# Layer-norm epsilon as a third statistics triple, two small products moved, and 512-column dummy products in a Perceiver kernel

### Which function is being tuned?

```python
def _layernorm(x, axis=-1, eps=1e-05):
    m = jnp.mean(x, axis=axis, keepdims=True)
    v = jnp.var(x, axis=axis, keepdims=True)
    return (x - m) / jnp.sqrt(v + eps)

x = x + xattn0(_layernorm(x), ctx_1024, mask)     # norm 0: 16 heads over 6272 keys
x = x + attn0(_layernorm(x))                      # norm 1: causal self attention
x = x + ffn0(_layernorm(x))                       # norm 2: router and 8 experts
x = x + xattn1(_layernorm(x), ctx_1024, mask)     # norm 3: 6272 keys again, then 64
x = x + attn1(_layernorm(x))                      # norm 4: delta rule, FIR branches, gate
x = x + ffn1(_layernorm(x))                       # norm 5: quantised feed-forward
```

### What does the change do?

The epsilon becomes a third triple of the statistics tile: its first two values are 0 and its third is D times epsilon, written once by GpSimd at the start. `bn_aggr` then reads three triples instead of two, signals GpSimd itself, and the instruction that added epsilon is gone with the wait ahead of it. The one-row product that opens the accumulation in bank 2 moves from behind norm 4 to ahead of it; norm 4's dummies go to bank 1, and behind its transpose there is one dummy instead of two. The product that sums the squares moves from ahead of expert 0 to behind it. The dummies of `stay_dense` have 512 columns instead of 256, and 20 and 1 of them take the places of 40 and 2.

```diff
+        stats9 = sb("stats9", [P, 9])
+        stats6 = stats9[:, 0:6]
-        veps = sb("veps", [P, 1])
...
         def norm_dve(dve, seq, i):
             rows = slice(0, P if i < 4 else S)
             seq(dve.bn_stats(stats6[rows], x[rows]))
-            seq(dve.bn_aggr(mv[rows], stats6[rows]))
-            dve.tensor_scalar(veps[rows], mv[rows, 1:2], LN_EPS, None, ALU.add).then_inc(sem("ln_var"), 1)
+            if i == 0:
+                dve.wait_ge(sem("zeroed"), 1)
+            dve.bn_aggr(mv[rows], stats9[rows]).then_inc(sem("ln_var"), 1)
             dve.wait_ge(sem("ln_rstd"), i + 1)
...
-            pool.tensor_tensor(rstd[rows], veps[rows], pows[rows, 0:1], ALU.pow).then_inc(sem("ln_rstd"), 1)
+            pool.tensor_tensor(rstd[rows], mv[rows, 1:2], pows[rows, 0:1], ALU.pow).then_inc(sem("ln_rstd"), 1)
...
         def stay_dense(pe, bank, k):
             for _ in range(k):
-                pe.matmul(ps[:, bank, 0:2 * P], ident.bitcast(F16)[:, 0:P], ident.bitcast(F16), start=True, stop=True)
+                pe.matmul(ps[:, bank, :], ident.bitcast(F16)[:, 0:P], cst[:, 0:2 * P].bitcast(F16), start=True, stop=True)
...
         def norm_pe(pe, i):
             if i:
-                stay_warm(pe, 2, WARM[i])
+                stay_warm(pe, 1 if i == 4 else 2, WARM[i])
...
-            if i < 5:
+            if i < 4:
                 stay_warm(pe, 2, 2 if i else 1)
+            if i == 4:
+                stay_warm(pe, 1, 1)
...
+            gate_up(0)
             pe.wait_ge(sem("squares"), 3)
             pe.matmul(ps[:, 1, 2 * D:2 * D + 3], C("ones"), squares[:, 2:5], start=True, stop=True)
-            for e in range(4):
+            for e in range(1, 4):
                 gate_up(e)
...
-            norm_pe(pe, 4)
             pe.matmul(ps[:, 2, 0:2 * S], C("ones", slice(0, 1)), C("tiny", slice(0, 1)).broadcast_to([1, 2 * S]),
                       start=True, stop=False)
+            norm_pe(pe, 4)
             pe.wait_ge(sem("ln_xnT"), 5)
             pe.wait_ge(sem("d_convw"), 1)
...
-            stay_dense(pe, 0, 40)
+            stay_dense(pe, 0, 20)
             pe.wait_ge(sem("d_mixed"), 1)
...
-            stay_dense(pe, 0, 2)
+            stay_dense(pe, 0, 1)
...
+            pool.memset(stats9[:, 6:8], 0.0)
+            pool.memset(stats9[:, 8:9], D * LN_EPS)
             pool.memset(zero[:], 0.0).then_inc(sem("zeroed"), 1)
...
-            seq(dve.bn_stats(stats6[:], paired))
-            seq(dve.bn_aggr(mv[:], stats6[:]))
-            dve.tensor_scalar(veps[:], mv[:, 1:2], LN_EPS, None, ALU.add).then_inc(sem("ln_var"), 1)
+            seq(dve.bn_stats(stats6, paired))
+            dve.bn_aggr(mv[:], stats9[:]).then_inc(sem("ln_var"), 1)
+            dve.wait_ge(sem("ln_var"), 2)
             dve.tensor_scalar(xn[:], paired, mv[:, 0:1], None, ALU.subtract).then_inc(sem("ln_xn"), 1)
```

More of the change, by code:

```diff
@@ L207, in late @@
             return v.rearrange("p (a b) -> p a b", a=shape[0]) if len(shape) > 1 else v
-        stats6 = sb("stats6", [P, 6])
+        stats9 = sb("stats9", [P, 9])
+        stats6 = stats9[:, 0:6]
         mv = sb("mv", [P, 2])
-        veps = sb("veps", [P, 1])
         half_r = sb("half_r", [P, 2])
```

### What did one profiled run look like?

How to read it: one execution, slowest core, us unless ns; L and a number is a source line. 1 busy time by engine, 2 the same in 40 slices (tenths; PEclk the granted TensorE clock), 3 DMA queues, 4 the chain that set the end, 5 groups by cost and what they waited for, 6 DMA issues and landing times.

```text
span 408.0 us, 11595 instructions
## 1 busy us (share of the span) xinstructions
PE 383.0 (94%) x4632; PEld 297.0 (73%) x4632; DVE 292.7 (72%) x762; ACT 287.8 (71%) x568; POOL 223.9 (55%) x163
## 2 busy tenths in 40 slices
PE   6988999999998999988989999999999999999995
PEld 3446777777777778867966777777777779878874
DVE  2788888888876777666767767987887777553544
ACT  3477888888787887646429998889988987444240
POOL 2497989999974655001006897877887661030000
PEclk9899999999999999998999999999999999999999
DMA  8899998989999998990004999999999999700000
GB/s 306 322 253 158 209 178 140 180 144 208 230 173 227 231 173 139 345 396 7 3 2 76 185 207 211 188 193 192 195 187 193 188 203 178 289 2 3 3 2 3
DMA packets 188390, 68.56 MB, mean 168 GB/s; under 512 B 183200, under 2 KB 183984, under 8 KB 187440
## 3 DMA queue, kind: packets, MB, share of 16 engines
q1 hardware_dynamic: 188048, 66.77, 81.6%
q10 hardware_dynamic: 288, 1.05, 0.7%
HBM read 21.90 MB, written 0.03 MB: 54 GB/s over the span
## 4 chain that ended last, share of the span: by engine, by line
PE 45%; DVE 23%; ACT 8%; DMA 8%; issue 7%; POOL 7%; SPq 1%; POOLq 0%; DVEq 0%; ACTq 0%
PE ps L521 16%; PE ps L489 13%; DVE probs L628 10%; DMA probsT<-halves 6%; POOL halves L591 4%; ACT probs L558 3%; DVE probsT L657 3%; PE ps L501 2%; PE ps L1096 2%; DMA moe<-in_ctxT 2%; ACT halves L565 2%; DVE U L646 2%; PE ps L763 1%; DVE halves L591 1%; PE ps L1203 1%
## 5 line engine op out<-in xcount | busy, mean ns | idle before, releaser
L591 POOL TENSOR_TENSOR halves<-probs,halves 128x896 f16<-128x896 f32 x75 | 141.7, 1893 | 60.8 <-ACT halves L565 59.5
L521 PE MATMUL ps<-ctxN,probsT 128*128 128x128 f16 x2352 | 149.0, 219 | 3.1 <-DMA probsT<-halves 2.5
L521 PEld LDWEIGHTS ps<-ctxN,probsT 128*128 128x128 f16 x2352 | 139.5, 98 | 16.7 <-issue 4.8
L489 PE MATMUL ps<-ctxT_parts,GT_parts 128*128 128x512 f16 (+1 forms) x660 | 143.0, 353 | 7.0 <-DVE negmax L628 6.8
L558 ACT ACTIVATE probs<-probs,shifted 128x896 f32<-128x896 f32 x112 | 115.7, 1033 | 7.3 <-DVE shifted L633 7.3
L489 PEld LDWEIGHTS ps<-ctxT_parts,GT_parts 128*128 128x128 f16 x660 | 59.4, 98 | 56.6 <-DVE negmax L628 9.3
L565 ACT CAST halves<-probs 128x896 f16<-128x896 f32 x93 | 86.0, 925 | 0.0
L646 DVE SCALAR_TENSOR_TENSOR U<-U,alpha,ps 128x128 f32<-128x128 f32 x112 | 38.6, 345 | 49.9 <-PE ps L521 49.5
L628 DVE CUSTOM_DVE_ANT_0 probs<-ps,zero,negmax 128x896 f32<-128x896 f32 x56 | 67.5, 1205 | 2.0 <-POOL halves L591 1.6
L628 DVE CUSTOM_DVE_ANT_0 probs<-ps,maskb,negmax 128x896 f32<-128x896 f32 x56 | 67.5, 1205 | 1.6 <-issue 0.7
L555 ACT ACTIVATE alpha<-negmax 128x1 f32<-128x1 f32 x96 | 28.4, 296 | 37.5 <-DVE negmax L628 36.1
(11 more groups left out here) (367 smaller groups left out, 383.4 us busy)
## 6 DMA issues: line engine op xcount, KB each, us to landing
moe<-in_ctxT SPq DMA_DIRECT2D x7, 448.0 KB, 7.6
moe<-in_mask SPq DMA_DIRECT2D x6, 448.0 KB, 10.2
moe<-in_gateT SPq DMA_DIRECT2D x2, 1024.0 KB, 9.2
moe<-in_upT SPq DMA_DIRECT2D x2, 1024.0 KB, 10.9
moe<-in_downT SPq DMA_DIRECT2D x2, 1024.0 KB, 12.4
moe<-in_fir_long SPq DMA_DIRECT2D x1, 2048.0 KB, 10.1
probsT<-halves SPq DMA_TRANSPOSE x93, 4.7
wv<-in_wv SPq DMA_DIRECT2D x2, 512.0 KB, 6.8
```

What stands on the lines that cost most here:

```text
L489: ins = pe.matmul(ps[:, 2 * b + h, 0:width], GT_parts[:, g_part, r * P:(r + 1) * P], ctxT_parts[:, keys:keys + width], start=(g_part == 0 ...
L521: ins = pe.matmul(ps[:, bank, 0:D], probsT_parts[:, b, p_part, k * P:(k + 1) * P], ctxN_parts[:, at:at + D], start=(p_part == 0 and c_part ...
L591: eng.tensor_tensor(halves_of(L, n)[:, 1, :], probs[:, n % BUFS, :], halves_of(L, n)[:, 0, :], ALU.subtract).then_inc(lower_of(L, n)[0], 1)
```

### What were the times without the change?

| what | us |
|---|---|
| median of 3 runs | 410.98 |
| the profiled execution's own time | 409.92 |
| its span in the trace | 408.0 |
| PE busy (94%) | 383.0 |
| DVE busy (72%) | 292.7 |
| ACT busy (71%) | 287.8 |
| POOL busy (55%) | 223.9 |

### What happened to the run time?

Change in run time: -0.41%.

The changed kernel took 409.22 us, the median of 22 runs (408.03 to 412.43). The kernel before took 411.0 us in 22 runs of the same series (409.6 to 413.11). The ratio is 0.9959, with a 95% interval of 0.9945 to 0.9973, so the change takes between 1.1 and 2.3 us off.

The account below looks back on a forecast made before the run. Where the change acts, a chain of short instructions handing over between engines was taken to bound the kernel, not busy time. Terms 0.08 + 0.21 + 0.85 + 0.21 = 1.35 us off 410.98 gave 409.6 us, range 409.0 to 410.5.

Parts of the forecast that it names:

- Norm 4: At norm 4, one-row product and dummies end by the time the row is ready, so the convolution starts earlier: 0.85 us.
- Norms 3 and 5: At these norms the dummies end 0.5 us and more before the row, so each gives its full 0.21 us.
- Norm 1: At norm 1 the subtraction, already issued right behind epsilon's instruction, starts about 0.09 us earlier: 0.08 us.
- Norm 2: At norm 2 the dummies, at a clock of 0.57, end together with the normalised row; TensorE cannot turn it earlier: 0.
- The squares' product: Around expert 0, the product only changes places in a stretch where TensorE is the limit: 0.
- The large dummies: In `stay_dense`, 512-column dummies are as many columns, with 0.23 us of slack behind the old ones: 0.
- The danger named: In the tail, TensorE's clock falls, small products take about twice as long: 412.2 us; slower by over 0.2%: chance 0.07.
- the second attention swallows the gain of norm 3: Behind norm 3, the second attention may absorb that norm's 0.2 us; no separate chance given.

### Why was the prediction right, and which terms were off?

The change made the kernel faster, as forecast: 409.22 us against a forecast of 409.6, inside the range of 409.0 to 410.5, and 411.0 before. The main cause is two shortenings of the chain of waits. The addition of epsilon leaves it at norms 2 to 5, and at norm 4 the one-row product and one dummy leave TensorE's queue between the transpose and the convolutions. A kernel with only these two parts took 409.65 us, 0.9962 of the time before (0.9942 to 0.9982), against 0.9959 for the whole change. TensorE's clock is not the main cause: among executions whose mean granted clock was 0.999 or more, the medians were 410.59 us before (22 of 35 executions), 408.60 with the two parts (6 of 12) and 408.84 with the whole change (11 of 22).

- **Norm 4 was to give 0.85 us and gave 0.81.** The forecast had the one-row product and the dummies end before the normalised row is ready, and so they did, with TensorE idle for 0.17 us. From the residual sum to the first convolution weights it went from 3.32 to 2.51 us. With only the one-row product ahead of the norm and one dummy fewer behind the transpose it was 2.67, with only the epsilon triple 3.14, so they give 0.65 and 0.18. Ten more dummies behind the transpose lengthened the stretch by 2.23 us, and the kernel took 412.59 us, 3.4 more than the changed one: nothing behind absorbs it. What makes up the rest of the 3.4 is open: the clock fell behind norm 4 in the trace, but the executions whose mean clock was 0.999 or more took 412.35 us as well.
- **Norms 3 and 5 were to give 0.21 us each and gave 0.18.** The instruction that added epsilon took 0.15 us and the pause ahead of it 0.04, not the 0.06 that the forecast had in its 0.21; the aggregation of three triples takes 0.02 us longer than that of two, and the forecast had it at next to nothing. Norm 1 gave 0.04 instead of 0.08.
- **Norm 2 was to give nothing and gave 0.18.** The prediction took the dummies, at a clock of 0.57 in the one trace it had, as a fixed bound as late as the row. That clock is not the rule: 22 of 35 executions of the kernel before had a mean granted clock of 0.999 or more, which leaves no room for such a fall. In all four traces with the triple the clock was 1.00 there, and the twelve dummy instructions took 1.42 us instead of 2.41. TensorE then waited for the row, and epsilon's instruction did count.
- **The squares' product was to cost or give nothing by its move, and it cost 0.25 us.** The step that failed is that in a stretch where TensorE is the limit the product only changes places. Ahead of expert 0 it followed another full-size product and cost 0.21 us; behind expert 0 it stands between 64-column tiles and cost 0.46 (the experts' stretch went from 12.51 to 12.98 us in the changed kernel, and to 12.97 in the one other trace with the move).
- **The large dummies gave nothing, as forecast.** 20 of them took 4.49 us and the 40 small ones 4.54, and both ended before the row that the next product waits for.
- **The danger named, a fall of TensorE's clock in the tail, did not come** in the changed kernel's trace: the stretch from the convolutions to norm 5's residual kept its 24.5 us. It did come in the trace with ten more dummies at norm 4, and cost 1.3 us; the forecast had put 2.6 us on it, without a sum. In 11 of 22 executions of the changed kernel the mean granted clock was below 0.999, against 13 of 35 before. Where it fell in them was not taken, so a fall in the tail is not excluded for them.
- **That the second attention swallows the gain of norm 3 is neither shown nor excluded.** Its stretch took 158.71 and 159.40 us in the traces without the triple and 159.01 to 160.17 in the four with it, so it varies by more than the 0.2 us in question.

With the terms as measured and a clock that holds in both kernels, the change takes off 0.04 + 0.18 + 0.18 + 0.81 + 0.18 - 0.25 = 1.14 us (norms 1 to 5, then the move), which would be 409.86 us. That is at the edge of the interval (1.1 to 2.3), and the medians differ by 1.78. No stretch shows where the other 0.6 us comes from; it may be noise. The fall of the clock at norm 2 is not it, as the executions without one differ by 1.75 us as well.

That fall does explain why the two traces differ by 1.53 us outside the large attentions: behind norm 2's transpose, a kernel with the squares' product in its old place needs 1.66 us to expert 0 at the lower level and 1.25 at the upper. Both traces without the triple showed the lower level there and all four with it the upper. The mean clocks speak for chance: at 0.999 or more stood 22 of 35 executions of the kernel before and 8 of 12 of the kernel with the triple alone.

The forecast of 1.35 us for the change came out near both figures partly by luck: the two errors at norm 2 and at the squares' product nearly cancel, and the measured time lies 0.6 us below what the terms give.

### What carries over to other kernels?

Where a small block waits for one engine's result, look at what stands in that engine's queue behind the producing instruction: a product that needs nothing from the chain goes ahead of the wait, not behind it, and dummies there should end before the consumer's operand is ready. Look twice before a full-size TensorE product goes between products of smaller tiles: here that cost 0.25 us more than its place next to another full-size one. When a gain is a few tenths of a microsecond and runs differ by four, cut the traces into stretches at the same instructions; 12 whole times did not separate the parts here. Before a clock level seen in one trace becomes a term of a sum, look at the mean clock of the other executions.

### What did the runs show that was not expected?

A full-size product cost 0.21 us beside another full-size one and 0.46 between products of 64-column tiles. Dummies that fit into a wait at the upper clock can outlast it at the lower: 20 products of 512 columns took 4.49 us at a granted clock of 1.00, and 6.18 us where the clock fell on the way, which made the next product 1.3 us late. The stretches with the large attentions vary between the traces by 1.5 us each (175.40 to 176.85 and 158.71 to 160.17), so a single profiled span says nothing about a change of 0.4%.
